# Keys of the cross-attention projected feature-major and stacked by DMAs, in an eight-core transformer block

**Profiler page.** The page is one execution under the profiler, slowest core; times in us unless marked ns, Lnnn a source line. Parts: engine busy times, 40 slices in busy tenths (PEclk is TensorE's granted clock), DMA queues, the critical chain, the costliest instruction groups (busy, mean ns, idle before and its releaser), DMA issues.

```text
span 191.5 us, 3862 instructions; the slowest of 8 cores (189.1 to 191.5 us)
## 1 busy us (share of the span) xinstructions
PE 170.1 (89%) x1386; PEld 139.3 (73%) x1386; DVE 142.0 (74%) x242; ACT 116.7 (61%) x233; POOL 112.1 (59%) x181
## 2 busy tenths in 40 slices
PE   7698969799779969399999698999999999999784
PEld 6377958589669948298878476778887878777463
DVE  0888869789999998962325988789789886753263
ACT  4146991456890556126333979988879887788210
POOL 3151398599999999990435878666585810012030
PEclk9979999999999999858999999999999999999999
DMA  3999600993543302300061200000000000000002
GB/s 91 344 282 348 214 3 0 276 375 65 193 192 94 127 0 65 157 0 0 0 217 38 77 1 1 5 4 1 6 3 3 5 4 1 1 5 5 0 15 94
DMA packets 4210, 15.85 MB, mean 83 GB/s; under 512 B 480, under 2 KB 1248, under 8 KB 2784
## 3 DMA queue, kind: packets, MB, share of 16 engines
q1 hardware_dynamic: 4192, 15.62, 24.3%
HBM read 15.02 MB, written 0.52 MB: 81 GB/s over the span
## 4 chain that ended last, share of the span: by engine, by line
PE 49%; POOL 23%; DVE 11%; ACT 9%; DMA 3%; issue 2%; SPq 1%; ACTq 0%; POOLq 0%; DVEq 0%
PE banks L382 17%; PE banks L581 9%; PE banks L614 8%; PE banks L603 8%; POOL kstg L1109 6%; POOL rbuf L1091 5%; POOL kr L1099 3%; DMA ct<-in_ctx 3%; POOL kstg L1107 2%; POOL kr L1096 2%; POOL kstg L1106 2%; DVE ang L852 2%; DVE w1l L916 2%; POOL x L1174 1%; PE banks L496 1%
## 5 line engine op out<-in xcount | busy, mean ns | idle before, releaser
L1006 DVE TENSOR_REDUCE nmx<-banks 128x1 f32<-128x512 f32 x64 | 42.2, 686 | 9.5 <-PE banks L581 8.3
L801 ACT ACTIVATE wt<-banks 128x512 f32<-128x512 f32 x64 | 35.7, 588 | 3.9 <-PE banks L603 2.4
L581 PE MATMUL banks<-kst,qst 128*128 128x512 f32 x64 | 28.1, 450 | 0.3 <-DVE nmx L1006 0.2
L603 PE MATMUL banks<-qst,kst 128*128 128x256 f32 x128 | 27.9, 306 | 0.5 <-ACT wt L801 0.5
L603 PEld LDWEIGHTS banks<-qst,kst 128*128 128x128 f32 x128 | 20.3, 189 | 5.4 <-ACT wt L801 2.8
L382 PE MATMUL banks<-x2h,w1h 128*128 128x256 f32 x64 | 19.4, 304 | 0.1
L382 PE MATMUL banks<-x2l,w1h 128*128 128x256 f32 x64 | 19.2, 300 | 0.0
L382 PE MATMUL banks<-x2h,w1l 128*128 128x256 f32 x64 | 19.1, 298 | 0.0
L614 PE MATMUL banks<-wt,va 128*17 128x128 f32 x512 | 17.1, 274 | 0.4 <-ACT wt L801 0.4
L1063 POOL TENSOR_TENSOR rstd<-veps,small_sb 128x1 f32<-128x1 f32 x8 | 4.4, 553 | 22.0 <-DVE veps L867 22.0
L730 ACT ACTIVATE g<-banks,small_sb 128x256 f32<-128x256 f32 x16 | 6.7, 470 | 16.1 <-PE banks L382 16.1
(11 more groups left out here) (179 smaller groups left out, 450.4 us busy)
## 6 DMA issues: line engine op xcount, KB each, us to landing
w1r<-in_w SPq DMA_DIRECT2D x4, 1024.0 KB, 13.1
w2r<-in_w SPq DMA_DIRECT2D x4, 1024.0 KB, 8.6
wkv<-in_wkv SPq DMA_DIRECT2D x2, 512.0 KB, 7.3
w1r<-in_l_wq SPq DMA_DIRECT2D x1, 1024.0 KB, 4.8
w2r<-in_l_wout SPq DMA_DIRECT2D x1, 1024.0 KB, 5.2
w2r<-in_l_wt SPq DMA_DIRECT2D x1, 1024.0 KB, 4.8
ct<-in_ctx SPq DMA_DIRECT2D x2, 256.0 KB, 4.5
x<-in_x SPq DMA_DIRECT2D x1, 512.0 KB, 6.8
```

The costliest lines, as they stand in the source:

```text
L581: pe.matmul(wait_bank(pe, "M", (u, n)), qst[:, u % RING, n // 2, n % 2, :], kst[:, 2 * q + n // 2, :], start=True, stop=True).then_inc(fil ...
L603: mm = pe.matmul(bank[number % SCORE_BANKS][:, pr * 2 * P:(pr + 1) * 2 * P], kst[:, 2 * q + pr, cols(n)], qst[:, u % RING, pr].rearrange(" ...
L801: act.activation(wt[:, number % WT_RING, :], bank[number % SCORE_BANKS], ACT.Exp, scale=float(HD) ** -0.5).then_inc(exp_done, 1)
L1006: dve.tensor_reduce(nmx[:, u, n:n + 1], group(dve, "M", (u, n)), AX.X, ALU.max, negate=True).then_inc(emptied("M", (u, n)), 1)
```

**Starting point.**

| | us |
|---|---|
| time, median of 3 (lowest, highest) | 192.99 (192.68, 193.49) |
| profiled execution: its own time | 193.33 |
| profiled execution: span of the slowest core (fastest) | 191.5 (189.1) |
| busy: PE, DVE, ACT, POOL | 170.1, 142.0, 116.7, 112.1 |
| chain that ended last, by engine | PE 49%, POOL 23%, DVE 11%, ACT 9%, DMA 3% |

**Reference program.**

```python
def reference(x, ctx, side, ...):               # x (4,512,512), ctx (4,512,256), side (4,512,2)
    x = x + L0_xattn(layernorm(x), ctx)         # energy = (ctx Wq)(ctx Wk)^T, softmax, mixes features
    x = x + L0_ffn(layernorm(x))                # 512 -> 2048 -> 512, gelu, router weights
    x = x + L1_xattn(layernorm(x), ctx, side, side)
    return x + L1_ffn(layernorm(x))             # ternary weights

def L1_xattn(x, ctx, pos, ctx_pos):             # 32 heads of 16
    q = (x @ Wq).reshape(b, n, 32, 16)
    k, v = split(ctx @ Wkv)                     # each (b, 512, 32, 16)
    q, k = rope(q, pos), rope(k, ctx_pos)       # pairs (x1, x2) -> (x1 cos - x2 sin, x1 sin + x2 cos)
    w = softmax(q k^T / 4)
    return (w v) @ Wout + bout
```

**Patch.** The key weights' columns are put into another order on the host, and the key products swap their operands, so that keys come out feature-major: 128 features in the partitions, 512 tokens along the row. The tables of cosines and sines are copied out by POOL and transposed by TensorE (`TB`). The partners of each pair are swapped by two DMAs between SBUF tiles of 512 KB each. POOL does four operations per key block (cosines, sines, sum, rest), ACT one rounding. Twelve DMAs of 256 KB then put the rows into `kst`, and two of 512 KB the rows of ones and zeros. `key_stack`, `key_stage` and the eight pairs of copies into `kst` are gone. Three more things move: `kh` ahead of the sines; ACT's rounding of the output weights behind the first query copy; DVE's addition of `b2` ahead of `w2_rest(2)`. The query-side rotation no longer waits for all keys.

```diff
 sync:
+            def key_rows():
+                sp.wait_ge(filled("VP", CT - 1), PLAN["VP", CT - 1][1] + 1)
+                for j, (rows, done) in enumerate(((ksw, k_hi), (ksw, k_hi), (kr, k_lo))):
+                    sp.wait_ge(done, CT)
+                    for half in range(2):
+                        r = 64 * half + HD * j
+                        for e in range(2):
+                            src = slice(64 * e + 32 * half, 64 * e + 32 * half + 32)
+                            sp.dma_start(f32(kst[r + e:r + HD:2]).rearrange("f (r b) n -> f r (b n)", b=CT), rows[src]).then_inc(kst_rows, 16)
+                for half in range(2):
+                    r = 64 * half + ROW_MAX
+                    sp.dma_start(f32(kst[r:r + HD]).rearrange("r n (a c) -> r (n a) c", c=P),
+                                 krow.unsqueeze(1).to_broadcast([HD, 2 * QUADS * S // P, P])).then_inc(kst_rows, 16)
             for c in range(SLOTS, CHUNKS + 2):
...
                 sp.dma_start(w2r[c % SLOTS][:], src).then_inc(ld_w2[c], 16)
+                if c == SLOTS:
+                    key_rows()
 tensor:
+                def operands(c_, w_, k):
+                    return (w_[:, k, cols(i)], c_[:, k, :]) if kind == "KP" else (c_[:, k, cols(i)], w_[:, k, D:2 * D])
...
+            for n in range(2):
+                pe.wait_ge(tables_spread, n + 1)
+                dst = wait_bank(pe, "TB", n)
+                for i in range(CT):
+                    tr = pe.transpose(dst[:, cols(i)], spread[:, n, i].rearrange("p e h f r -> p (e h f r)"), ident)
+                tr.then_inc(filled("TB", n), 1)
...
-            def key_stack(q):
-                pe.wait_ge(kst_done, q + 1)
-                for pr in range(2):
-                    dst = wait_bank(pe, "KT", 2 * q + pr)
-                    for i in range(CT):
-                        tr = pe.transpose(...)
-                    tr.then_inc(filled("KT", 2 * q + pr), 1)
...
-                        wait_read(pe, "KT", 2 * q)
-                        wait_read(pe, "KT", 2 * q + 1)
+                        pe.wait_ge(kst_rows, 16 * (12 + 2))
 scalar:
+            act.activation(kh[:], group(act, "QKP", 1), ACT.Identity, bias=bqk[:, 1:2]).then_inc(qk_hi, 1)
             act.wait_ge(angles, 9)
...
-            act.activation(kh[:], group(act, "QKP", 1), ACT.Identity, bias=bqk[:, 1:2]).then_inc(qk_hi, 1)
...
             for i in range(CT):
                 key_copy(i)
+            for i in range(CT):
+                wait_read(act, "KP", i)
+            for e in range(2):
+                act.dma_start(ksw[64 * e:64 * e + 64], kr[64 - 64 * e:P - 64 * e]).then_inc(k_swap, 16)
             for i in range(T):
                 round_tokens("XT", i, xth, xt_hi)
+            for n, dst in enumerate((cost, sint)):
+                act.activation(dst[:], group(act, "TB", n), ACT.Copy).then_inc(emptied("TB", n), 1)
...
+            def key_round(b):
+                act.wait_ge(k_rope, b + 1)
+                act.activation(ksw[:, b, :].bitcast(F32R), kr[:, b, :], ACT.Copy).then_inc(k_hi, 1)
             gelu(0)
             w2_round(0)
+            for b in range(2):
+                key_round(b)
             w1_round(2)
             gelu(1)
             w2_round(1)
+            for b in range(2, CT):
+                key_round(b)
             w2_round(2)
             w1_round(3)
             gelu(2)
-            key_stack(0)
...
-            w2_round(CHUNK_OUT)
...
             query_copy(0, slice(FIRST, D))
+            w2_round(CHUNK_OUT)
 gpsimd:
+                if part == 1:
+                    for n, table in enumerate((cosd, sind)):
+                        pool.wait_ge(tables, n + 1)
+                        for e in range(2):
+                            for half in range(2):
+                                last = pool.tensor_copy(spread[:, n, :, e, half], table[:, 0:CT, :, e]...)
+                        last.then_inc(tables_spread, 1)
...
+            def key_cosines(b):
+                wait_read(pool, "KP", b)
+                wait_read(pool, "TB", 0)
+                pool.wait_ge(k_swap, 16 * 2)
+                pool.tensor_tensor(kr[:, b, :], kr[:, b, :], cost[:], ALU.mult).then_inc(k_cos, 1)
+            def key_sines(b):
+                wait_read(pool, "TB", 1)
+                pool.tensor_tensor(ksw[:, b, :], ksw[:, b, :], sint[:], ALU.mult).then_inc(k_sin, 1)
+                ...
+                pool.tensor_tensor(kr[:, b, :], kr[:, b, :], ksw[:, b, :], ALU.add).then_inc(k_rope, 1)
+            def key_rest(b):
+                pool.wait_ge(k_hi, b + 1)
+                pool.tensor_tensor(kr[:, b, :].bitcast(F32R), kr[:, b, :], ksw[:, b, :], ALU.subtract).then_inc(k_lo, 1)
...
-            pool.wait_ge(tables, 2)
-            rotate_keys(0)
+            for b in range(CT - 1):
+                key_cosines(b)
             for i in range(T):
                 inverse_root(1, i)
...
-            for i in range(1, CT):
-                rotate_keys(i)
-            pool.wait_ge(k_rope, CT)
-            for q in range(QUADS - 1):
-                key_stage(q)
+            key_cosines(CT - 1)
+            for b in range(CT):
+                key_sines(b)
+            for b in range(CT):
+                key_rest(b)
```

More of the change, by code:

```diff
@@ L82, in attention_step @@
     return [e for e in order if e[0] in FILL_KINDS or 0 <= e[1] < UNITS]
-FILL_KINDS = ("T", "OP", "OA", "X4T", "X4R", "X3R", "FF", "QP", "KC", "LM", "LN", "TA", "TS", "TW", "LV", "AZ", "HOT")
+FILL_KINDS = ("T", "OP", "OA", "X4T", "X4R", "X3R", "FF", "QP", "LM", "LN", "TA", "TS", "TW", "LV", "AZ", "HOT")
 FILL_MID = {3 + n: [("TW", 0, n)] for n in range(2 * KF)}
@@ L90 @@
         13: [("LM", 0, 0), ("OP", 1, 0)], 14: [("X4T", 0, 0), ("OP", 1, 1)]}
-START = [("LV", 2, 1), ("S", 0, 0), ("KC", 6, 0), ("M", 0, 0), ("S", 1, 0), ("KC", 7, 0), ("TA", 0, 0), ("M", 0, 1), ("LN", 2, 1),
+START = [("LV", 2, 1), ("S", 0, 0), ("M", 0, 0), ("S", 1, 0), ("TA", 0, 0), ("M", 0, 1), ("LN", 2, 1),
          ("M", 0, 2), ("M", 0, 3)]
@@ L110, in psum_plan @@
     order += [("XT", i, 6 + i) for i in range(T)]
+    order += [("TB", n, n) for n in range(2)]
     order += [("AT", k, 2 + k) for k in range(CT)]
@@ L115, in psum_plan @@
     order += [("F2", i, 5 - i) for i in range(T)]
-    order += [("KT", n, 6 + n % 2) for n in range(2 * QUADS - 2)]
-    order += [("X3T", 0, 0), ("QP", 0, 1), ("KT", 2 * QUADS - 2, 3), ("KT", 2 * QUADS - 1, 1)]
+    order += [("X3T", 0, 0), ("QP", 0, 1)]
     start = iter((2, 0, 6, 7) * LEAD)
@@ L199, in build @@
         t_above = sb("t_above", [P, D])
+        krow = t_above[0:HD, 0:P]
         ones = sb("ones_sb", [P, P])
@@ L207, in build @@
         zeros = x2h[:, 0, 0:P]
-        kstg = sb("kstg", [P, 2, CT, 4, 64], F32R)
-        qstg = sb("qstg", [P, STAGE_RING, 4, 64], F32R)
+        ksw = sb("ksw", [P, CT, D])
+        o = overlay("place_q", 2 * D,
+                    [("rw_sb", [P, D], F32), ("b2_sb", [P, D], F32)],
+                    [("qstg", [P, STAGE_RING, 4, 64], F32R)])
+        rw, b2, qstg = (o[n] for n in ("rw_sb", "b2_sb", "qstg"))
         nmx = sb("nmx", [P, UNITS, 4])
-        nms = sb("nms", [P, 2, 2, P], F32R)
-        mrow = sb("mrow", [4, 2, 2, P])
+        o = overlay("place_t", 2 * S,
+                    [("cost", [P, S], F32), ("sint", [P, S], F32)],
+                    [("nms", [P, 2, 2, P], F32R), ("mrow", [P, 2, 2, P], F32)])
+        cost, sint, nms, mrow = (o[n] for n in ("cost", "sint", "nms", "mrow"))
         ots = sb("ots", [P, 2, P])
@@ L244, in build @@
                     [("wkv", [P, KC, 2 * D], F32), ("ct", [P, KC, S], F32), ("cth", [P, KC, S], F32R),
-                     ("ctl", [P, KC, S], F32R), ("wkvh", [P, KC, 2 * D], F32R), ("rw_sb", [P, D], F32), ("b2_sb", [P, D], F32)],
+                     ("ctl", [P, KC, S], F32R), ("wkvh", [P, KC, 2 * D], F32R)],
                     [("wkvl", [P, KC, 2 * D], F32R)],
                     [("kst", [P, 2 * QUADS, S], F32R)])
-        wkv, ct, cth, ctl, wkvh, rw, b2, wkvl, kst = (o[n] for n in (
-            "wkv", "ct", "cth", "ctl", "wkvh", "rw_sb", "b2_sb", "wkvl", "kst"))
+        wkv, ct, cth, ctl, wkvh, wkvl, kst = (o[n] for n in ("wkv", "ct", "cth", "ctl", "wkvh", "wkvl", "kst"))
         o = overlay("place_g", 2 * 2 * FPC * N,
+                    [("spread", [P, 2, CT, 2, 2, 2 * HALF, 4], F32)],
                     [("g", [P, 2, FPC, N], F32), ("gh", [P, 2, FPC, N], F32R)],
@@ L254, in build @@
                     [("fth", [P, KF, N], F32R), ("ftl", [P, KF, N], F32R), ("bout_sb", [P, D], F32), ("bias_sb", [P, D], F32)])
-        g, gh, gl, fth, ftl, boutb, biasb = (o[n] for n in ("g", "gh", "gl", "fth", "ftl", "bout_sb", "bias_sb"))
+        spread, g, gh, gl, fth, ftl, boutb, biasb = (o[n] for n in ("spread", "g", "gh", "gl", "fth", "ftl", "bout_sb", "bias_sb"))
         CHUNK_Q = CHUNKS
@@ L267, in build @@
         free = [sem("bank_free%d" % b) for b in range(8)]
-        angles, tables = sem("angles"), sem("tables")
```

(110 more changed lines are left out.)

**Forecast.** The prediction took POOL's key rotation and staging, 36 to 81 us, to bound the kernel, with DVE limiting the gain. Terms -5 (1.5 us start charge included), -2.2 and +1.9 gave about -5 us: 188.0 us, range 183.5 to 194.0.

**Outcome.** Change in run time: +10.7%.

The kernel with the change takes 214.28 us (213.72 to 214.68), against 193.44 us before: a ratio of 1.1075, with a 95% interval of 1.103 to 1.1119.

A forecast was written before the change was run, and what follows sets the result against it.

The forecast's parts named there:

- POOL, and the waits for it: Feed-forward layer waits behind POOL's key work from 36 to 81 us; sixteen plain operations, 23 to 29 us, end near 70.
- ScalarE's rounding of the keys: Between gelu and weight rounding it waits for POOL, which puts 2 to 4 us into the feed-forward layer.
- The start: Ahead of the first attention's copies, ACT gets two table copies (1.2 us) and two DMA issues; 1.5 us net charged.
- The four copies into the stack, -2.2 us: Of sixteen ACT copies taken away, four are on the chain when attention starts; 2.2 us saved.
- the rounding of the output weights, +1.9 us: The output weights' rounding moves in front of attention's first units and adds 1.9 us.
- the 5 us of the feed-forward layer: Third layer norm's transposes, at 97.04 us before, come about 5 us earlier, the 1.5 us charge included.
- The stack: 4 MB moved inside SBUF at a spread load's rate, 5.2 us per 1 MB: 21 us after about 62, ready in time.
- the strongest way to the other side: Stack at half rate takes 42 us, first maxima wait until about 110 us, kernel 198 us; slower by over 0.5%: 0.18.
- volume: Rival in the 128-partition follow-up: 4 MB more through the queue cost in any form; over 206 us; no chance given.
- order: Rival in the 128-partition follow-up: ScalarE's early output-weight rounding and the queue's wait for POOL; over 206 us; no chance given.

**Why the prediction was wrong.**

The change made the kernel 10.75% slower, 214.3 us against 193.4 us, where 188.0 us was forecast. The main cause: the stack of keys is written by DMAs whose destination is 8 or 16 partitions each. The key rows moved at 104 GB/s, and the 4 MB, ones and zeros included, issued from 65.8 us on, were in place only near 115 us; TensorE had finished its work ahead of them at 100.6 us and stood still. When the same 4 MB, on the same queue with the same waits, went over all 128 partitions (a form that leaves out the placing of the keys), they ran at 422 GB/s, the first product that reads the stack (the first maxima product) came at 102.49 instead of 119.92 us, and the kernel took 192.9 us.

- **POOL, and the waits for it.** The prediction said that POOL's staging of the keys bound the feed-forward layer, and that POOL, with sixteen plain operations in its place, would be done with the keys near 70 us. The sixteen took 31.2 us (8.6 + 7.9 + 7.6 + 7.1), a little over the 23 to 29 us forecast, and ended at 66.9 us, so this held. The feed-forward layer fell from 57.4 to 51.5 us. TensorE's transposes of the keys went out of it as well, and its busy time there fell from 49.8 to 44.7 us; how much of the 5.9 us comes from that and how much from POOL was not separated. Of the 2 to 4 us that ScalarE's rounding of the keys was to put into the layer, the rows show four roundings of 0.63 us and a wait for POOL of 1.7 us.
- **The start.** The stretch ahead of the feed-forward layer was charged with 1.5 us and cost 2.5 us: the feed-forward layer began at 42.06 instead of 39.57 us. ScalarE got two DMA issues and two table copies ahead of the copies that TensorE waits for; the wait grew from 1.44 to 2.83 us, and after it several products started 0.43 us apart instead of 0.23 us, the granted clock being lower. Together, the third layer norm's transposes came at 93.57 instead of 96.88 us: 3.3 us earlier, where 5 us were forecast.
- **The four copies into the stack, -2.2 us, and the rounding of the output weights, +1.9 us.** Together they were forecast at -0.3 us, and this sum came out by two errors that cancel. With the 4 MB spread over 128 partitions, the stretch from the third layer norm's transposes to the first maxima product took 8.2 us (94.27 to 102.49 us), before the change 8.1 us: the rounding ran from 99.89 to 101.79 us, half of it while TensorE still had feed-forward products, and the key transposes (1.5 us) that stood there before are gone. From the first maxima product to the end of the span it was 86.6 us, before 86.5 us: where the copies had been on the chain, VectorE's maxima and layer norm (1.29 and 0.57 us) are. So core 0 ended 2.4 us earlier than before, not 5.3 us, and what is missing lies in the 5 us of the feed-forward layer, of which 2.6 us came in this form. The gain of the whole change without the narrow rows is 0.6 to 1.9 us, by three times of 191.64 to 192.88 us.
- **The stack, the step that failed.** The prediction took the rate of a spread 1 MB load, 5.2 us, for transfers that each reach 8 or 16 partitions, and from it 21 us for the stack, ready in time and so without a cost. This is the term that failed: the stack took about 50 us, and the kernel lost 20.8 us. The rows gave no price for such a destination; what the prediction named as the strongest way to the other side, half that rate, with 198 us, was the real case and still too mild. The rate was about half (104 GB/s against 1 MB in 5.2 us, 202 GB/s), but the transfers started at 65.8 us, not 62, as the queue first waited for the first chunk's last products, at 65.2 us, to load weights into their place. Three things were added behind them. The ones and zeros, 1 MB in pieces of 512 bytes, share the queue: issued at 41 us, ahead of the keys, they give back 9.7 us (204.6 us). The output weights land behind the rows, and ScalarE rounds them ahead of the first copy of the query stack: with the rounding later, 4.1 us come back (210.2 us). And TensorE's granted clock was at 0.50, its 1.2 GHz level, after 19.3 us of standing still: from the first maxima product to the end took 1.5 us more than before. With the ones and zeros issued early and the rounding later, both in one kernel, it took 200.1 and 202.0 us, 3.8% more than before the change: the 3 MB of key rows alone still cost some 7 us.

That the number of engines is the limit is refuted: with transfers of 16 rows in place of 8, all 16 engines were busy instead of half, the rate rose to 119 GB/s only, and the kernel took 208.2 us. That volume or order alone is the cause is refuted by the form over 128 partitions. That the narrow source is the cause is refuted by the two transfers that swap the partners: from 64 partitions into 64 they moved 240 GB/s, while 16 rows from 64 partitions moved 119 GB/s. The pieces of 512 bytes alone went into 16 partitions at 90 GB/s, so that the narrow destination is the larger part of the price of the ones and zeros too (at 119 GB/s 1 MB takes 2.9 us less than at 90, at 422 GB/s another 6.3 us less). The 204.6, the 210.2 and the sixteen-row rates rest on one run each.

The Trainium skill, "SBUF — State Buffer", section "Door 1: The DMA port swizzle", says that DMA bandwidth depends on how many of SBUF's 16 ports the partitions reach, and that four neighbouring partitions share one. By it 16 neighbours reach four ports; an estimate from that page's 435 GB/s for sixteen is 109 GB/s for four, and the measured 104 and 119 GB/s lie on both sides of it, the 422 GB/s of the form over 128 partitions just under the whole. The Trainium skill, "DMA: Bandwidth & Descriptors", section "Why a DMA increments its semaphore by 16 and not by 1", says that a DMA from SyncE's queue uses the largest number of engines up to 16 that divides the slowest dimension of both sides, which is 8 for 8 rows from 32; the measured share of the engines, 0.49 with 8 rows and 1.02 with 16, agrees.

**What to carry to other kernels.**

Price a DMA by where it lands: take the rate from a row whose destination covers as many partitions, and where there is none, measure one before work is moved from an engine into such transfers. Then follow what stands behind it in the same queue; here loads that had nothing to do with the keys came 18 us late, and an engine that waited for them in program order held the stage back further. An engine freed of 22 us of work in a stage gave 5.9 us at most: VectorE was as full there before (47.4 us of 57.4, POOL 47.8) and kept its 47.5 us, now of 51.5 us.

**What the runs showed of the hardware.**

- Into 8 of 16 neighbouring partitions, transfers within SBUF ran at 104 GB/s with half of the DMA engines busy; into all 16 at 119 GB/s with all of them busy, a packet of 8 KB taking 1.1 us; in pieces of 512 bytes into 16 at 90 GB/s; from 64 partitions into 64 at 240 GB/s; over 128 partitions at 422 GB/s, a packet taking 0.31 us.
- Issuing a transfer is not always cheap for the queue: one of 512 KB in pieces of 512 bytes, behind thirteen others, held SyncE's queue for 18.30 us, and the 1 MB load behind it for 11.79 us; the two of 512 KB together took 1.44 us when issued at 41.31 us, with only the rest of three weight loads ahead of them.
